# Dense pass of a two-layer graph kernel: the first layer's scale and shift fused with its normalisation on VectorE

**Profile.** How to read it: one execution, slowest core, us unless ns; L and a number is a source line. 1 busy time by engine, 2 the same in 40 slices (tenths; PEclk the granted TensorE clock), 3 DMA queues, 4 the chain that set the end, 5 groups by cost and what they waited for, 6 DMA issues and landing times. The chain is left out here.

```text
span 5107.2 us, 82410 instructions
## 1 busy us (share of the span) xinstructions
PE 4068.1 (80%) x18257; PEld 3059.4 (60%) x18257; DVE 3742.1 (73%) x13690; ACT 2796.6 (55%) x7488; POOL 2873.5 (56%) x4025
## 2 busy tenths in 40 slices
PE   7885477778777677667649988998889997988887
PEld 2464366677666555555536666666567774666665
DVE  7996599999999566556636766766569995766665
ACT  0253477777777444434424544554479995545443
POOL 0277455555555577777667777777510005777775
PEclk9998799999999766666667887888799997998988
DMA  1132543344433222222222222222246664333332
GB/s 29 33 99 67 96 143 137 138 142 142 138 137 134 83 57 60 58 57 57 52 59 80 78 80 78 79 79 81 61 154 215 215 217 122 88 97 100 101 103 74
DMA packets 273086, 513.31 MB, mean 101 GB/s; under 512 B 88750, under 2 KB 128986, under 8 KB 272826
## 3 DMA queue, kind: packets, MB, share of 16 engines
q1 hardware_dynamic: 188154, 329.63, 20.3%
q0 software_dynamic: 84672, 181.14, 13.0%
HBM read 303.09 MB, written 223.76 MB: 103 GB/s over the span
## 5 line engine op out<-in xcount | busy, mean ns | idle before, releaser
L1280 POOL DMA_INDIRECT src_rows<-embed,gather_idx x392 | 402.0, 1025 | 184.0 <-issue 116.8
L1497 ACT COPY carry<-ps_a 32x136 f32<-32x136 f32 x392 | 103.6, 264 | 672.7 <-PE ps_a L1588 665.6
L1280 POOL DMA_INDIRECT dst_rows<-embed,gather_idx x392 | 376.4, 960 | 119.5 <-issue 119.5
L1083 PE MATMUL ps_x<-w2c,e1T 128*128 128x256 f32 (+1 forms) x782 | 226.0, 431 | 237.2 <-DVE x L917 236.6
L1046 PE MATMUL ps_hth<-r,rw 128*128 128x256 f32 x1564 | 376.7, 393 | 0.6 <-ACT rw L979 0.6
L1797 PE MATMUL n_ps_z<-n_wsum,n_hT 128*128 128x256 f32 x1564 | 359.3, 380 | 0.0
L1046 PEld LDWEIGHTS ps_hth<-r,rw 128*128 128x128 f32 x1564 | 313.6, 201 | 48.8 <-ACT rw L979 1.4
L1586 PE MATMUL ps_a<-vals,same_src 128*128 128x136 f32 x784 | 237.7, 396 | 104.7 <-ACT carry L1497 61.7
L1083 PEld LDWEIGHTS ps_x<-w2c,e1T 128*128 128x128 f32 (+1 forms) x782 | 152.5, 209 | 280.8 <-issue 258.3
L1797 PEld LDWEIGHTS n_ps_z<-n_wsum,n_hT 128*128 128x128 f32 x1564 | 287.4, 190 | 33.6 <-DVE n_hT L1718 0.3
L1628 PE MATMUL ps_kv<-qkv,cT 128*128 128x256 f32 x784 | 284.6, 528 | 15.0 <-DVE vals L1403 7.7
(11 more groups left out here) (258 smaller groups left out, 12879.5 us busy)
## 6 DMA issues: line engine op xcount, KB each, us to landing
embed<-e SPq DMA_DIRECT2D x260, 198.0 KB, 2.8
x_rows<-x SPq DMA_DIRECT2D x130, 396.0 KB, 2.9
n_x_in<-x_rows SPq DMA_DIRECT2D x130, 396.0 KB
xt<-in_x_dram SPq DMA_DIRECT2D x130, 384.0 KB
out_dram<-n_o_sb SPq DMA_DIRECT2D x130, 384.0 KB
keys<-sorted_key_rows SPq DMA_DIRECT2D x98, 256.0 KB, 3.5
krow<-key_rows SPq DMA_DIRECT2D x49, 256.0 KB, 3.2
hrow<-key_rows SPq DMA_DIRECT2D x49, 256.0 KB, 3.5
```

Of the source, the lines that this page charges most:

```text
L1083: o = pe.matmul(ps_x[0:p, j, :], e1T[:, mg % 2, j, 0:p], c["w2c"][:, :], start=True, stop=True)
L1280: pool.indirect_dma_start(tile[:, slot, j, :], None, source[:, :], bass.IndirectOffsetOnAxis(idx[:, islot, kind, j:j + 1], 0)).then_inc(lo ...
L1497: nc.scalar.copy(carry[QUAD:, j, :], ps_a[QUAD:, j, 0:VW]).then_inc(carry_ready, 1)
```

**Timings so far.**

| what | value |
|---|---|
| median of 3 runs | 5113.4 us (5108.89 to 5114.1) |
| profiled execution, span | 5107.2 us |
| TensorE busy (matmul) | 4068.1 us, 80% |
| VectorE (DVE) busy | 3742.1 us, 73% |
| ScalarE (ACT) busy | 2796.6 us, 55% |
| GpSimd (POOL) busy | 2873.5 us, 56% |
| stretch 1200 to 1400 us, in the dense pass: VectorE busy | 189.96 us |
| the same stretch: ScalarE, GpSimd busy | 153.12 us, 112.20 us |

**Computes.**

```python
h = relu(layernorm(x, eps=1e-5))                   # (50000, 256)
e = h @ W_P_w + W_P_b + W_pos                      # (50000, 128), "e0"
e = layernorm(e + agg1, eps=1e-6) * ln1_s + ln1_b  # agg1 = 0 in the dense pass, "e1"
e = layernorm(e + agg2, eps=1e-6) * ln2_s + ln2_b
x = x + e @ inv_w + inv_b                          # "x2"
# then a second graph layer on relu(layernorm(x)), which needs H.T @ H
```

**Change tried.** The normalisation is split otherwise. The first VectorE instruction now computes (e0 - mean) * scale, into `n1`; a second one, placed later in VectorE's step, computes n1 * rstd + shift, into `e1`. Each is three instructions of 128x128. GpSimd's two instructions on 128x384 are gone, and with them its waits for `n1`; it still copies the column of node data next to `e1`, now under a semaphore of its own (`e1_aux`), for which the store of `e1` waits.

```diff
--- before.py
+++ after.py
@@ -702,7 +702,7 @@
         e0_ready = sem("e0_ready")
         e0_aux = sem("e0_aux")
         n1_ready = sem("n1_ready")
-        e1_scaled = sem("e1_scaled")
+        e1_aux = sem("e1_aux")
         e1_ready = sem("e1_ready")
         e1_turned = sem("e1_turned")
         e1T_ready = sem("e1T_ready")
@@ -773,6 +773,7 @@
                 if exists(g):
                     p, n = shape(g)
                     pace(sp, sp_passed, e1_ready, g + 1)
+                    pace(sp, sp_passed, e1_aux, g + 1)
                     sp.dma_start(nodes(t["E1"], g), e1[0:p, mg % 4, 0:n, :]).then_inc(e1_stored[mg % 4], 16)
                 g, mg = s - T, m - T
                 if exists(g):
@@ -823,15 +824,8 @@
                 g, mg = s - L, m - L
                 if exists(g):
                     p, n = shape(g)
-                    es = e1[0:p, mg % 4, 0:n, 0:D]
                     stored(pool, e1_stored, g, mg, pool_passed)
-                    pace(pool, pool_passed, stat[SE1], g - 3)
-                    pace(pool, pool_passed, e1_turned, g - 3)
-                    pool.tensor_copy(e1[0:p, mg % 4, 0:n, D], aux[0:p, 1, bass.ds(g * G, n)])
-                    pace(pool, pool_passed, n1_ready, g + 1)
-                    pool.tensor_tensor(es, n1[0:p, mg % 2, 0:n, :], spread(c["ln1s"], p, n, D), ALU.mult).then_inc(e1_scaled, 1)
-                    pace(pool, pool_passed, e1_scaled, g + 1)
-                    pool.tensor_tensor(es, es, spread(c["ln1b"], p, n, D), ALU.add).then_inc(e1_ready, 1)
+                    pool.tensor_copy(e1[0:p, mg % 4, 0:n, D], aux[0:p, 1, bass.ds(g * G, n)]).then_inc(e1_aux, 1)
 
             run_steps(pool, step, STEPS, LO, HI, UN)
 
@@ -890,11 +884,11 @@
                 g, mg = s - L, m - L
                 if exists(g):
                     p, n = shape(g)
-                    need(dve, e1_scaled, g - 1)
+                    need(dve, e1_ready, g - 1)
                     for j in range(n):
-                        o = dve.tensor_scalar(n1[0:p, mg % 2, j, :], e0[0:p, mg % 4, j, 0:D],
-                                              nmean[0:p, before, SE0, j:j + 1], rstd[0:p, before, SE0, j:j + 1],
-                                              ALU.add, ALU.mult)
+                        o = dve.scalar_tensor_tensor(out=n1[0:p, mg % 2, j, :], in0=e0[0:p, mg % 4, j, 0:D],
+                                                     scalar=nmean[0:p, before, SE0, j:j + 1], in1=c["ln1s"][0:p, :],
+                                                     op0=ALU.add, op1=ALU.mult)
                     o.then_inc(n1_ready, 1)
                 if exists(gh):
                     need(dve, inv_ready, gh + 1)
@@ -905,6 +899,18 @@
                 if exists(g):
                     p, n = shape(g)
                     last = mean_var(SE1, m, p, n, g)
+
+                g, mg = s - L, m - L
+                if exists(g):
+                    p, n = shape(g)
+                    need(dve, n1_ready, g + 1)
+                    stored(dve, e1_stored, g, mg)
+                    need(dve, e1_turned, g - 3)
+                    for j in range(n):
+                        o = dve.scalar_tensor_tensor(out=e1[0:p, mg % 4, j, 0:D], in0=n1[0:p, mg % 2, j, :],
+                                                     scalar=rstd[0:p, before, SE0, j:j + 1], in1=c["ln1b"][0:p, :],
+                                                     op0=ALU.mult, op1=ALU.add)
+                    o.then_inc(e1_ready, 1)
 
                 g, mg = s - X, m - X
                 if exists(g):
```

**Estimate beforehand.** VectorE was taken to bound the dense pass. Added and freed time cancelled, leaving `kn`'s wait, with slips 1.0 to 1.4 us a step, times 131: 130 to 185 us, so 5260 us, range 5170 to 5330.

**Outcome.** Change in run time: +3.6%.

The changed kernel took 5291.92 us (median of 4 runs, 5289.68 to 5294.3) against 5111.15 us for the kernel before, measured beside it: a ratio of 1.0364, 95% interval 1.0349 to 1.0378, or 181 us more. In the profiled executions the dense pass, from VectorE's first statistics of `xt` to its last copy of `hth`, grew from 1139.3 us (558.26 to 1697.56) to 1315.9 us (558.06 to 1873.97). That is 176.6 us of the 180.8 us between the two spans, so the loss is in the pass that was changed.

The account below looks back on a forecast made before the run.

Parts of the forecast that it names:

- VectorE bounds the dense pass: Dense pass: VectorE is busy 189.96 of 200 us, so a microsecond on its queue counts in each of 131 steps.
- The three added instructions cost 0.78 us a step: VectorE's queue: three new scale-and-shift instructions of 128x128 add 0.78 us a step, read from three like them in the trace.
- GpSimd's addition held up the negated mean: VectorE's 12-element negated mean, 0.88 us, waits for GpSimd's bias addition; freed by the change, it gives back about 0.72 us.
- the exchange is even: VectorE's step: 0.78 us added against about 0.72 us from the negated mean and 0.05 from `w`, nil before `kn`.
- `kn`, which meets the addition: VectorE's `kn`, with two SBUF operands, moves to about 1210.17, into GpSimd's 1.80 us addition, and waits for its end.
- The hold is 1.0 us: VectorE's `kn` waits 1.0 us for the addition's end, more if the new instructions delay GpSimd's small ones.
- `w` would be caught if `kn` slipped past: VectorE's `w`: if GpSimd slips so far that `kn` passes first, `w` is held instead, for about 0.9 us.

**Why the prediction was right, and where it was short.**

The fusion made the kernel 3.6% slower, 181 us, because it took 2 us of a step from GpSimd, which had time to spare, and moved the work that was left there so that a different small VectorE instruction was caught by it. The main cause is one instruction: `kn`, a product of 3 elements a partition, is held by GpSimd's 1.80 us bias addition and takes 1406 ns where it took 155. Moved, together with its follower `w`, to where no long GpSimd instruction runs, it took 163 ns, and the fused kernel fell from 5292 to 5159 us with all its work kept.

- *VectorE bounds the dense pass, so its time counts in each of 131 steps.* Right: it was busy 190 of 200 us before and 192 after, the step grew by 1.31 us, and 131 such steps make 172 of the 181 us. Read from start to start in one step of each kernel, the three added instructions took 0.76 us and `kn` 1.26 more (1.33 where it had 0.07), the negated mean `nmean` 0.72 less and `w` 0.05 less, the normalisation and `x2` 0.02 more each: 1.29 us, by which that step grew (8.30 to 9.59).
- *The three added instructions cost 0.78 us a step.* Right: they took 0.76 us from start to start. With the bias addition cut to one column in both kernels, the fused one had a step of 8.34 us and the unfused one of 7.58, a difference of 0.76 us too, 100 us in all; it holds the small gain on `w` (153 against 248 ns), so the fusion's price without that is somewhat more.
- *GpSimd's addition held up the negated mean, which will be free and give 0.72 us back; `w` gives another 0.05.* Right: `nmean` fell from 876 to 174 ns and `w` from 214 to 147. That the addition had been the cause shows in the unfused kernel with the addition cut: there `nmean` took 174 ns too and the kernel 5040 us against 5112.
- *So the exchange is even, and what is left is `kn`, which meets the addition.* Right in its mechanism, and even to within 0.16 us: without the hold the fused kernel's step was 8.34 us with the addition cut and 8.45 with all work kept and `kn` and `w` moved, against 8.29 in the kernel before. The even exchange is the trap: the addition's hold was not removed with GpSimd's work, it was only moved to another instruction. `kn`, with two SBUF inputs, ended 0.01 to 0.03 us after the addition in each of 20 steps, and with the addition in three pieces `kn` got away at the end of a piece, 0.58 us after it started, where it had taken 1.41. The Trainium skill, page "SBUF — State Buffer", section "SBUF: two separate sides", describes a port pair that VectorE and GpSimd share as an exclusive lock, held for a whole instruction, which VectorE needs for an operation with two SBUF inputs (against a GpSimd instruction that reads SBUF) or in a two-port mode. The traces agree with that.
- *The hold is 1.0 us, and more if the new instructions delay GpSimd's small ones.* This term was mis-sized: the hold was 1.26 us, by which the step fell with the addition cut. `kn` came 2.07 us after the end of `k`, the instruction that lets GpSimd go on (1213.76 after 1211.69), where it was put; but the addition did not start 1.31 us after it, as taken over from the kernel before, but 1.66 us (1213.35). Three of GpSimd's small instructions, which now run beside the three new ones of VectorE, took 316, 310 and 316 ns where they had taken about 190. A GpSimd instruction that starts later ends later, and `kn` waits for its end: 0.35 us more. Against that, the 1.0 us was the whole time of `kn` up to the addition's end, with the 0.15 us that it takes when free not taken off, so that two errors cancelled in part. The prediction had named the delay and left it to the range; with 1.26 us in the sum and the exchange even, the estimate would have been about 5278 us (5113 and 131 times 1.26) and not 5260.
- *`w` would be caught if `kn` slipped past.* It did not come to this: `kn` was caught in 125 of 131 steps, and the other six, at the end of the pass, have no addition any more. With the addition in three pieces both were caught in most steps; `kn` took 420 ns in the mean and `w` 600.

About 4 us more came from the 13 turns of the unrolled loop (3.25 us over the median step against 2.97). VectorE's idle time there has no releaser in the profile. Across the kernels it ranged from 2.97 to 4.18 us; what sets it stays open, and it was not tried.

**What to carry to other kernels.**

Before moving work between VectorE and GpSimd, list which VectorE instructions can be held by GpSimd, and place each against the *end* of GpSimd's long instructions in the new order: a 3-element product took 1.4 us here. Moving two such small instructions by a few places gave back 132 us, more than the 100 us that three whole VectorE instructions a step cost. When an engine that isn't the bottleneck loses work, what it does next starts earlier, and the question is what that will meet.

**What the runs showed of the hardware.**

- The hold does not go by the number of tensor operands alone. `nmean`, with a single SBUF source, was held (876 against 174 ns), while the statistics of 128 elements took 266 ns in the mean both in the kernel before, where half of them ran beside GpSimd's long instructions, and in the fused one, where none did. The instructions with one PSUM and one SBUF tensor were not held either: in the fused kernel with `kn` and `w` moved, the three that make `e0` took 337 ns each beside the addition, and 343 in the one with the addition cut.
- GpSimd is held too: in the fused kernel three of its small instructions went from about 190 ns to between 310 and 316 beside VectorE's three with two SBUF tensors, and from 800 to 1600 us they ended 0.04 to 0.06 us after one of those in 230 of 240 cases. VectorE's three kept their pace there (0.76 us). With `kn` and `w` moved, GpSimd's two copies kept about 0.19 us, and VectorE's three took 0.80.
- Cutting a GpSimd instruction in three makes it dearer: 725 ns a piece, 2.1 us in all against 1.8.
